# Cross-attention: a fourth PSUM bank for the maxima, and three single-head banks for the transposed scores

## The diff under test

The ring of the units has four banks in place of three. The transposed scores have three banks in place of four, used in turn: every head's scores wait for the exponential three heads back, and each exponential covers one head (512 columns) in place of two (1024). The order of work on TensorE is the same; the semaphores count heads in place of pairs.

```diff
-    PRING, RING = 4, 3
+    PRING, RING, SRING = 4, 4, 3
...
-        p_st = m.pb("p_st", [P, 2, 2, CH], F32, st)
+        p_st = m.pb("p_st", [P, SRING, CH], F32, st)
...
-                def transposed_scores(n, pair):
+                def transposed_scores(n, hh):
                     _, rho, g, c, j, off = steps[n]
-                    if pair == 0 and n in FIRST_OF:
+                    u = GH * n + hh
+                    if hh == 0 and n in FIRST_OF:
                         pe.wait_ge(s_rows[rho % 2], 16 * (rho // 2 + 1))
-                    if n >= 1:
-                        pe.wait_ge(s_exp, 2 * n + pair - 1)
-                    for h in (0, 1):
-                        hh = 2 * pair + h
-                        last = pe.matmul(p_st[0:keys[j], pair, h, off:CH],
-                                         ks[:, g % 2, hh * KT + j * P:hh * KT + j * P + keys[j]],
-                                         qs[:, g % 2, hh * T + c * CH + off:hh * T + (c + 1) * CH],
-                                         start=True, stop=True)
-                    last.then_inc(s_st, 1)
+                    if u >= SRING:
+                        pe.wait_ge(s_exp, u - SRING + 1)
+                    pe.matmul(p_st[0:keys[j], u % SRING, off:CH],
+                              ks[:, g % 2, hh * KT + j * P:hh * KT + j * P + keys[j]],
+                              qs[:, g % 2, hh * T + c * CH + off:hh * T + (c + 1) * CH],
+                              start=True, stop=True).then_inc(s_st, 1)
...
                     for pair in range(2):
                         if n < NSTEP:
-                            transposed_scores(n, pair)
+                            transposed_scores(n, 2 * pair)
+                            transposed_scores(n, 2 * pair + 1)
                         ring(n, pair)
...
-                    for pair in range(2):
-                        a.wait_ge(s_st, 2 * n + pair + 1)
-                        a.activation(pw[0:keys[j], n % PRING, 2 * pair:2 * pair + 2, off:CH],
-                                     p_st[0:keys[j], pair, :, off:CH], ACT.Exp, scale=1.0 / 4.0).then_inc(s_exp, 1)
+                    for hh in range(GH):
+                        u = GH * n + hh
+                        a.wait_ge(s_st, u + 1)
+                        a.activation(pw[0:keys[j], n % PRING, hh, off:CH], p_st[0:keys[j], u % SRING, off:CH],
+                                     ACT.Exp, scale=1.0 / 4.0).then_inc(s_exp, 1)
```

More of the change, by code:

```diff
@@ L756, in values @@
                     else:
-                        pe.wait_ge(s_exp, 2 * n + 2)
+                        pe.wait_ge(s_exp, GH * (n + 1))
                     for hh in range(GH):
@@ L838, in mask @@
                     blk = pw[0:keys[j], n % PRING, :, off:off + P]
-                    g.wait_ge(s_exp, 2 * n + 2)
+                    g.wait_ge(s_exp, GH * (n + 1))
                     g.affine_select(out=blk, in_=blk, compare_op=ALU.is_ge, fill=0.0, base=0,
@@ L947, in _ @@
                     if n >= 2:
-                        sp.wait_ge(s_st, 2 * group_end[n - 2])
+                        sp.wait_ge(s_st, GH * group_end[n - 2])
                     key_stack(sp, m, n)
```

## What the kernel has to compute

```python
def _L0_xattn_ref(query, key, value, Wq, Wk, Wv, Wo):
    ...
    scores = jnp.einsum('bhqd,bhkd->bhqk', q, k) / jnp.sqrt(jnp.float32(dk))
    causal = jnp.tril(jnp.ones((Sq, Sk), dtype=bool))
    scores = jnp.where(causal[None, None], scores, jnp.float32(-1000000000.0))
    p = jax.nn.softmax(scores, axis=-1)
    x = jnp.einsum('bhqk,bhkd->bhqd', p, v)
    x = x.transpose(0, 2, 1, 3).reshape(B, Sq, D)
    return x @ Wo.T
...
x = x + _L0_attn_ref(_layernorm(x, axis=-1), ...)
x = x + _L0_xattn_ref(_layernorm(x, axis=-1), ctx_1024, ctx_1024, ...)
x = x + _L0_ffn_ref(_layernorm(x, axis=-1), ...)
```

## The kernel as it stood

| what | value |
|---|---|
| time, median of 3 | 1218.3 us (1213.98 to 1219.08) |
| profiled execution, its own time | 1224.0 us |
| its span | 1222.2 us |
| transposed scores, first and last start | 386.1 and 796.6 us |
| TensorE busy, whole span | 1116.3 us (91%) |
| VectorE busy | 791.0 us (65%) |
| ScalarE busy | 504.4 us (41%) |

### Its profile

One profiled execution on the slowest core, in us unless ns is written; L12 is line 12 of the kernel. 1 busy time (PEld: TensorE's weight loads), 2 busy tenths in 40 slices (PEclk: granted clock), 3 DMA queues, 4 the chain that ended last, 5 costly groups with the idle time before them and its releaser, 6 DMA issues. The chain is left out here.

```text
span 1222.2 us, 23172 instructions
## 1 busy us (share of the span) xinstructions
PE 1116.3 (91%) x8541; PEld 702.2 (57%) x8542; DVE 791.0 (65%) x1570; ACT 504.4 (41%) x664; POOL 276.0 (23%) x300
## 2 busy tenths in 40 slices
PE   3889999998859999999999999988999999999992
PEld 1456776776522333333333333268988888888981
DVE  5666666665859988888888887037645444444454
ACT  2344554553311466666666666833112112211220
POOL 3200000001400325345152233524640000000046
PEclk9899999999975999999999999987999999999997
DMA  6050000000295722854391422203951111111124
GB/s 200 1 199 1 0 0 0 0 0 27 84 179 113 131 71 83 136 153 139 39 203 64 139 69 71 69 1 143 426 183 45 51 43 51 44 51 45 42 83 142
DMA packets 59087, 107.54 MB, mean 88 GB/s; under 512 B 5965, under 2 KB 47886, under 8 KB 55950
## 3 DMA queue, kind: packets, MB, share of 16 engines
q1 hardware_dynamic: 55950, 98.26, 28.4%
q0 software_dynamic: 3072, 8.39, 2.1%
HBM read 64.30 MB, written 42.34 MB: 87 GB/s over the span
## 5 line engine op out<-in xcount | busy, mean ns | idle before, releaser
L872 DVE TENSOR_REDUCE mx_part<-p_ring 128x1 f32<-128x512 f32 (+4 forms) x640 | 334.1, 577 | 53.8 <-PE p_ring L771 35.0
L826 ACT ACTIVATE pw<-p_st 128x1024 f32<-128x1024 f32 (+4 forms) x296 | 258.1, 918 | 170.5 <-PE p_st L742 169.6
L771 PE MATMUL p_ring<-ks,qs 96*128 96x512 bf16 (+4 forms) x640 | 202.1, 357 | 20.9 <-DMA qs<-q_parts 12.7
L771 PEld LDWEIGHTS p_ring<-ks,qs 96*128 96x128 bf16 x640 | 59.1, 98 | 188.9 <-DVE mx_part L872 139.1
L742 PE MATMUL p_st<-qs,ks 98*128 98x512 bf16 (+4 forms) x592 | 159.2, 356 | 3.7 <-DMA qs<-neg_rows 1.9
L1457 ACT ACTIVATE h<-p_h 128x1024 f32<-128x1024 f32 x52 | 53.2, 1023 | 233.9 <-PE p_h L1072 233.9
L759 PE MATMUL p_acc<-pw,vg 128*32 128x512 f32 (+4 forms) x1184 | 142.9, 555 | 3.6 <-POOL pw L840 3.1
L1072 PE MATMUL p_h<-xT,w_sb 128*128 128x256 bf16 x1104 | 126.2, 275 | 1.6 <-DVE xT L1469 0.4
L1085 PE MATMUL p_y<-w_sb,xhl 128*128 x1104 | 124.3, 273 | 0.0
L1072 PEld LDWEIGHTS p_h<-xT,w_sb 128*128 x1104 | 108.0, 99 | 17.6 <-issue 4.5
L1085 PEld LDWEIGHTS p_y<-w_sb,xhl 128*128 128x128 bf16 x1104 | 107.1, 98 | 12.0
(11 more groups left out here) (159 smaller groups left out, 1338.0 us busy)
## 6 DMA issues: line engine op xcount, KB each, us to landing
w_img<-w_shared SPq DMA_DIRECT2D x16, 1024.0 KB, 5.0
w_sb<-w_img SPq DMA_DIRECT2D x8, 2048.0 KB, 25.3
xhl<-in_L_ffn_routed_up SPq DMA_DIRECT2D x8, 1024.0 KB, 8.1
xhl<-in_L_ffn_routed_down SPq DMA_DIRECT2D x8, 1024.0 KB, 7.6
xb<-x_slots SPq DMA_DIRECT2D x26, 256.0 KB, 2.7
x_slots<-zeros SPq DMA_DIRECT2D x23, 256.0 KB, 3.3
y_slots<-ysb SPq DMA_DIRECT2D x23, 256.0 KB, 2.2
ks<-k_parts SPq DMA_DIRECT2D x24, 208.0 KB, 7.7
```

The source lines that it names most:

```text
L771: last = pe.matmul(bank[:, 0:w], qs[0:STACK, g % 2, h * T + i * P:h * T + (i + 1) * P], ks[0:STACK, g % 2, h * KT + k0:h * KT + k0 + w], s ...
L826: a.activation(pw[0:keys[j], n % PRING, 2 * pair:2 * pair + 2, off:CH], p_st[0:keys[j], pair, :, off:CH], ACT.Exp, scale=1.0 / 4.0).then_i ...
L872: v.reduce_max(mx_part[:, h * TPC + i % TPC, k0 // CH:k0 // CH + 1], bank[:, 0:w], AX_X).then_inc(s_taken, 1)
```

## A guess before measuring

The prediction took TensorE to carry the stage, with gaps, and ScalarE to set the pace in the last steps. Minus 5 us and plus 7.5 us were taken as no change, at 1221 us, range 1208 to 1235.

## On the chip

Change in run time: +1.2%.

The changed kernel took 1233.12 us (median; 1229.85 to 1233.28) against 1218.37 us before: a ratio of 1.0122, interval 1.0093 to 1.0151. It is slower by 1.2%; the time lies inside the forecast range, above the forecast 1221 us and outside "within 0.5%".

A forecast was written before the change was run, and what follows sets the result against it.

The forecast's parts named there:

- the middle steps: Full steps with ring units: a new gap takes the old one's place, gaining perhaps 0.05 us each, 5 us in all.
- All three terms: Middle steps gain 5 us; last steps lose 3 to 4 us; narrow diagonal steps lose 4 us.
- The wait for the bank: Fourth head's scores wait for the first head's exponential; bank free about 1.15 us after the first head's scores.
- the last steps: 18 steps without ring units: ScalarE sets the pace, 0.2 us more each, losing 3 to 4 us.
- The gain from the ring's fourth bank: TensorE's gaps waiting for VectorE, 0.25 to 0.3 us per step, 25 to 30 us in all, could mostly go.
- the new gap: TensorE before the fourth head's scores: about 0.9 us of work before the bank is free, leaving 0.2 to 0.25 us.
- The narrow steps: 36 narrow diagonal steps, with little to put between the heads, lose perhaps 0.1 us each, 4 us in all.
- The way to a faster kernel: Banks released earlier, new gap mostly vanishes beside two ring units, 0.2 us per step kept: 1204 us; faster had chance 0.22.

## Review

### Why the forecast of no change missed a loss of 1.2%

The cause of the loss: with three banks the fourth head's scores wait for the first head's exponential of the same step, about 1.14 us after the first head's scores, and TensorE has less than that to do in between. With four score banks and three ring banks the kernel took 1215.19 us, with three and three 1243.44: the fourth score bank is worth 28.2 us. The fourth ring bank gave back 10 to 15 of them (1233.12 us for the change). Single-head exponentials with four score banks cost nothing (ratio 0.9981 to before, 0.9956 to 1.0006).

The forecast added up a gain of 5 us in the middle steps and losses of 7.5 in the narrow and the last ones, 2.5 us in all; measured were 14.8. That 1233.12 us still lies inside its range, 1208 to 1235, is due to the width of the range. All three terms erred to the same side.

**The wait for the bank was right.** The forecast reckoned 1.15 us from the first head's scores until their bank is free (0.38 for the matmul, 0.1 to the exponential, 0.59 for it; these make 1.07, and the other 0.08 was given no name). Measured: 1.14 us in the last steps, of which 0.49 to the start of the exponential, 0.60 for it and 0.05 until TensorE goes on. In full steps (512 columns) with ring entries the interval between the third and fourth head's scores grew from 0.22 to 0.39 us on average, so the gap of 0.2 to 0.25 that was forecast was 0.17.

**The gain from the ring's fourth bank was sized on the wrong step.** The forecast took one step of 3.16 us, with 0.27 us of waiting for VectorE, for all of some 100, and put the gain at 0.25 to 0.3 us a step. The mean full step before was 3.04. In the third chunk of queries of a group they took 3.14, in the fourth, with the most steps, 2.97: there the ring's weight loads waited little (0.14 us a step against 0.49 in the third chunk, those behind the value matmuls left out), and the new gap had little to replace. So after the change the third chunk's fell to 3.10 and the fourth's rose to 3.14. In all the full steps lost 0.07 us each, where a gain of 0.05 was forecast: +5.5 us over 83 steps, not minus 5. With a new gap of 0.17, the ring's fourth bank thus gave about 0.10 us a step. Here the forecast's sign failed.

**The narrow steps were under-priced.** For the diagonal steps of 128 to 384 columns 0.1 us each was forecast, 4 us in all; they went from 1.95 to 2.27 us, 7.7 us over 24 of them. The interval between the third and fourth head's scores grew by more than in the full steps, from 0.11 to 0.47 us. With four score banks the narrow steps were back at 1.94.

**In the last steps, the loss was right in sign and wrong in reason.** The forecast was that ScalarE sets the pace there, because four single exponentials take four times 0.59, 2.37 us, and that this costs 3 to 4 us. They took 2.06 us together, 0.12 more than two pairs back to back (1.94), and ScalarE idled 0.39 us in each step. The pace was TensorE's wait: 1.14 us to the fourth head's scores, 0.32 to the values, 1.00 to the next step, 2.46 us against a mean of 2.11 before. With four score banks the same steps took 1.96, with the same single exponentials. The last 18 steps lost 6.0 us; about 1.6 of that is a stretch at half the granted clock (1.2 GHz) that the changed kernel met after ten us in which TensorE was busy for 7.77: two steps took 4.89 and 2.70 us there that took 3.58 and 2.45 in the kernel that differs from it by the ring's fourth bank alone. The other 4.4 us are near the 3 to 4 that were forecast, by luck, as the reason was another.

**The way to a faster kernel, as the forecast put it,** was that the new gap mostly vanishes and 0.2 us per step of the ring's gain is kept, 1204 us. When the fourth head's scores were moved behind the next ring entries, the full steps did fall from 3.11 to 2.95 us, and the fourth ring bank was then worth 20.9 us (1237.19 against 1216.28). The time came back only to that of the kernel before (ratio 0.9986, 0.996 to 1.0012): 2.95 is about 0.1 us less than the 3.04 of before, not 0.2, and the narrow and the last steps still took 2.11 and 2.46 us, where before they took 1.95 and 2.11.

**Why the ring's bank gave less than it can.** With the fourth head's scores moved it is worth 21 to 24 us, with the change's order 10 to 15; per full step it is 0.19 us against 0.07 in the traces, which is the clearer difference. Both waits stand on one engine in a fixed order. While TensorE stood for the score bank, VectorE emptied the ring; what the fourth ring bank saved was then partly time that TensorE would have stood anyway. The traces agree with this: with three ring banks, the ring's weight loads waited 79.6 us for VectorE between 440 and 740 us in the change's order, and 103.6 with the fourth head's scores moved, while the wait for the score bank fell from 45.3 to 8.4. With four ring banks the ring's wait was 70.7 and 78.2 us: the bank took 8.9 us off it in the one order and 25.4 in the other.

### What to carry to other kernels

When a bank moves from one ring to another, price the ring that loses it as a loop: release time (matmul, start of the reader, the reader, the signal back) against the work that the writer has in program order before it comes round to the same bank. Here 1.14 us against two further score matmuls and one or two ring units was a gap in 80 of the 83 full steps; moving one matmul behind more work took 16.8 us away without another bank. And take the size of a wait from the mean over all steps, by kind, not from one step of a timeline: the step chosen took 3.16 us, the mean was 3.04, and that of the fourth chunk, with 39 of the 83 full steps, 2.97.

### What the runs showed of the hardware

Splitting an exponential of 1024 columns into two of 512 cost ScalarE little, 0.12 us for the four heads of a step. One of 512 alone took 0.60 us, but four in a row took 2.06 us, so that each next one started (2.06 - 0.60) / 3 = 0.49 us after the one before: they overlapped by about 0.11 us. Twelve in a row, in the kernel with four score banks, took 6.01 us, again 0.49 us from start to start. Two pairs in a row took 1.94 us and one alone 1.02, so that the second started 0.92 us after the first and they overlapped by 0.10. The Trainium skill, page "ScalarE: Activation LUTs", section "What ACT_TABLE_LOAD costs", says that back-to-back activations overlap by about 93 ns; the trace shows a little more, 0.10 to 0.11 us. A sum of the lengths of single instructions, as the forecast made it, counts that overlap as cost.
